# Attention's output pairs spread over fifteen places of the shared expert's first chunk, the gate folded into the projection weights, and the first products moved into attention's end

### What does this kernel compute?

```python
h = _layernorm(x, axis=-1) * (1 + ca) + sa
# attn: per head softmax(q k^T / sqrt(32)) v, then
#   out = ctx @ Wproj.T + bproj
x = x + ga * _L0_attn_ref(h, ...)
h = _layernorm(x, axis=-1) * (1 + cb) + sb
# ffn:
probs = jax.nn.softmax(h @ Wr, axis=-1)
topw, topi = jax.lax.top_k(probs, 4)              # weights over their sum
shared = silu(h @ Wsg) * (h @ Wsu) @ Wsd * sigmoid(h @ Wse)
# slot of a token in its expert by a running count; beyond 64 it is dropped
# y_pair = expert(h)[slot] * weight
x = x + gb * (shared + sum of y_pair)
```

### What was edited?

All buffers of `finish` are now reserved up front, in memory that attention uses too, where attention's own buffers leave room or have been used for the last time. In attention's last pair of heads VectorE multiplies the projection weights by ga of batch 0 and splits them, and does the same to the bias; ga of batch 1 is multiplied in as well, and the weights are switched to it at place 7 of the first chunk. The first tiles of the context and of x are loaded there, and the first three of four blocks of pair 0's products are taken at attention's very end. The last normalisation is done in two halves, and the block no longer waits for the last context stores. In `finish` the gate's product is gone, x is added straight from PSUM into the loaded tile of x, pair 2 is projected at places 0 to 2 of the chunk, and each pair's work is spread over places -1 to 14 counted from its own start, so that three pairs overlap. GpSimd takes the reciprocal root three pairs ahead rather than two. The routed experts start one place earlier, and the last combining lies at place 131 rather than 132, ahead of the last shared sum.

```diff
--- before.py
+++ after.py
...
+def reserve(nc, part):
+    late = {}
+    def take(stack, name, shape, dt=F32):
+        late[name] = stack.enter_context(nc.sbuf_tensor(name, shape, dt))
+    with ExitStack() as middle, ExitStack() as after:
+        def mid(name, shape, dt=F32):
+            take(middle, name, shape, dt)
+        mid("wp_h", [P, KT, D], F32R)
+        mid("wp_l", [P, KT, D], F32R)
+        mid("ct", [P, 2, KT, P])
+        mid("ct_h", [P, 2, KT, P], F32R)
+        mid("ct_l", [P, 2, KT, P], F32R)
...
+        keep("h2h", [P, KT, T], F32R)
+        keep("h2l", [P, KT, T], F32R)
...
+    late["wp_raw"] = part[:].rearrange("p h s -> p (h s)").rearrange("p (k n) -> p k n", k=KT).bitcast(F32)
+    return late
...
+        wg = h2[:, 0:2].rearrange("p a r n -> p (a r) n")
+        ga = h2[:, 2]
+        bias_in, bias_g = (late["h2t"][:, n].rearrange("p k n -> p (k n)") for n in range(2))
+        bp, sel = late["bp"], late["sel"]
...
+            def first_ct(u):
+                for r in range(2):
+                    eng.dma_start(ct[HN * (u % 4):HN * (u % 4 + 1), r, KT - 1], cnorm[0:HN, r * P:(r + 1) * P])\
+                        .then_inc(s_ct[r], 16)
+            def load_late():
+                eng.wait_ge(s_stk, 16 * (MOVES * PAIRS - 8))
+                eng.dma_start(part[:].rearrange("p h s -> p (h s)").bitcast(F32),
+                              wproj.rearrange("p k n -> p (k n)")).then_inc(s_wp, 16)
+                eng.wait_ge(s_proj, 2 * PAIRS)
+                for b in range(B):
+                    eng.dma_start(ga[:, b], mod_rows[0][b:b + 1, :].to_broadcast([P, D])).then_inc(s_ga, 16)
+                eng.dma_start(bias_in, bproj.to_broadcast([P, D])).then_inc(s_bp, 16)
+                eng.dma_start(late["cb_t"][:], mod_rows[2][0:1, :].to_broadcast([P, D])).then_inc(ready["cb_sb_loaded"], 16)
+                eng.dma_start(late["sb_t"][:], mod_rows[1][0:1, :].to_broadcast([P, D])).then_inc(ready["cb_sb_loaded"], 16)
+                eng.dma_start(late["wrse"][:], wr_se).then_inc(ready["router_loaded"], 16)
+                eng.wait_ge(s_cst, 16 * GROUPS * (PAIRS - 3))
+                for r in range(2):
+                    eng.dma_start(x1[:, r], x_rows[r * P:(r + 1) * P, :]).then_inc(s_x1l[r], 16)
+                    eng.dma_start(ct[:, r, 0:KT - 1], ctx_v[:, 0:KT - 1, r * P:(r + 1) * P]).then_inc(s_ct[r], 16)
             load_w(1)
...
                 if u == PAIRS - 2:
-                    eng.wait_ge(s_stk, 16 * (MOVES * PAIRS - 8))
-                    eng.dma_start(part[:].rearrange("p h s -> p (h s)").bitcast(F32),
-                                  wproj.rearrange("p k n -> p (k n)")).then_inc(s_wp, 16)
+                    load_late()
...
+                if u == PAIRS - 1:
+                    eng.wait_ge(s_fold, 3 * KT + KT)
+                    for r in range(2):
+                        eng.dma_start(h2[:, 2, r], x_rows[(2 + r) * P:(3 + r) * P, :]).then_inc(s_x1l[r], 16)
+                    eng.wait_ge(s_cst, 16 * GROUPS * (PAIRS - 2))
+                    for r in range(2):
+                        eng.dma_start(ct[0:2 * HN, r, KT - 1], ctx_v[0:2 * HN, KT - 1, r * P:(r + 1) * P])\
+                            .then_inc(s_ct[r], 16)
+            store_ctx(PAIRS - 2)
+            first_ct(PAIRS - 2)
+            eng.wait_ge(s_cn, PAIRS)
+            first_ct(PAIRS - 1)
+            eng.wait_ge(s_cn, PAIRS + 1)
+            store_ctx(PAIRS - 1)
             eng.wait_ge(s_wp, 16)
+            eng.wait_ge(s_ga, 16 * B)
+            eng.wait_ge(s_bp, 16)
...
+            eng.wait_ge(s_used, len(order))
+            eng.wait_ge(s_pre, 2)
+            eng.wait_ge(s_fold, 3 * KT)
+            for r in range(2):
+                for k in range(KT - 1):
+                    for m, (a, w) in enumerate(((ct_h, wp_h), (ct_h, wp_l), (ct_l, wp_h))):
+                        eng.matmul(late[f"ps_acc{r}"][:], a[:, r, k, :], w[:, k, :],
+                                   start=(k == 0 and m == 0), stop=False)
...
+            def fold():
+                eng.wait_ge(s_wp, 16)
+                eng.wait_ge(s_ga, 16 * B)
+                for k in range(KT):
+                    eng.tensor_tensor(wg[:, k], wp_raw[:, k], ga[:, 0], ALU.mult).then_inc(s_fold, 1)
+                for k in range(KT):
+                    eng.wait_ge(s_fold, k + 1)
+                    eng.tensor_copy(wp_h[:, k], wg[:, k]).then_inc(s_fold, 1)
+                for k in range(KT):
+                    eng.wait_ge(s_fold, KT + k + 1)
+                    eng.tensor_tensor(wp_l[:, k], wg[:, k], wp_h[:, k].bitcast(F32), ALU.subtract).then_inc(s_fold, 1)
+                eng.memset(sel[:].bitcast(F32), 0.0).then_inc(s_bias, 1)
+                eng.wait_ge(s_bp, 16)
+                for b in range(B):
+                    rows = slice(2 * HN * b, 2 * HN * (b + 1))
+                    eng.tensor_tensor(bias_g[rows], bias_in[rows], ga[rows, b], ALU.mult).then_inc(s_bias, 1)
+                for k in range(KT):
+                    eng.tensor_tensor(wp_raw[:, k], wp_raw[:, k], ga[:, 1], ALU.mult).then_inc(s_fold, 1)
+                eng.wait_ge(s_bias, 3)
+                eng.tensor_copy(bias_in.bitcast(F32R), bias_g).then_inc(s_bias, 1)
+                for b in range(B):
+                    q = 2 * HN * b
+                    eng.memset(sel[q:q + 1, b].bitcast(F32), 1.0)
+                    eng.memset(sel[q + HN:q + HN + 1, b].bitcast(F32), 1.0)
+                    eng.tensor_copy(bp[q:q + HN], bias_g[q:q + HN]).then_inc(s_bias, 1)
+                eng.wait_ge(s_bias, 4)
+                for b in range(B):
+                    q = 2 * HN * b + HN
+                    eng.tensor_tensor(bp[q:q + HN], bias_g[q:q + HN], bias_in[q:q + HN], ALU.subtract)\
+                        .then_inc(s_bias, 1)
+            def split_first_ct():
+                for r in range(2):
+                    eng.wait_ge(s_ct[r], 16)
+                    eng.tensor_copy(ct_h[:, r, 0:KT - 1], ct[:, r, 0:KT - 1]).then_inc(s_bias, 1)
+                for r in range(2):
+                    eng.wait_ge(s_bias, 9 + r)
+                    eng.tensor_tensor(ct_l[:, r, 0:KT - 1], ct[:, r, 0:KT - 1],
+                                      ct_h[:, r, 0:KT - 1].bitcast(F32), ALU.subtract).then_inc(s_pre, 1)
...
+                    if u == PAIRS - 1 and kt == 0:
+                        fold()
                     if kt == 4 and u >= 1:
                         inverse(u - 1)
+                    if u == PAIRS - 1 and kt == 5:
+                        split_first_ct()
...
-            eng.reciprocal(rsum[:], ps_o[:, 1]).then_inc(s_rs, 1)
-            eng.wait_ge(s_rs, PAIRS)
-            eng.tensor_tensor(cnorm[:], ps_o[:, 0], rsum[:], ALU.mult).then_inc(s_cn, 1)
-def finish(nc, x, wp_raw, bproj, wr_se, mod_rows, ctx_t, wsh, wgu, wd_a, wd_b, x1_d, res_d, xe_d, ye_d, ident, out):
+            for r in range(2):
+                eng.wait_ge(s_ct[r], 48)
+            for half in range(2):
+                cols = slice(2 * P * half, 2 * P * (half + 1))
+                eng.reciprocal(rsum[:, cols], ps_o[:, 1, cols]).then_inc(s_rs, 1)
+                eng.wait_ge(s_rs, PAIRS + half)
+                eng.tensor_tensor(cnorm[:, cols], ps_o[:, 0, cols], rsum[:, cols], ALU.mult).then_inc(s_cn, 1)
...
-    SLOT0, SLOT_LEN = 3, 5
-    ROUTE_END = PTS * FT
-    STARTS = [41 + (54 * e) // 15 for e in range(E // 2)]
+    SLOT_LEN = 5
+    SWITCH = 7
+    TAIL = 34
+    STARTS = [40 + (54 * e) // 15 for e in range(E // 2)]
     GOT = 4
     REST = TT - QC
     LAST = PTS * FT * (CH - 1)
     STEPS = 14
-    ROWS = 3
-    LATE = 1
-    BR = 64
-    HALF_AT = [LAST + 4 + (30 * h) // (2 * TT) for h in range(2 * TT)]
+    ROWS = H2_ROWS
+    HALF_AT = [LAST + 3 + (30 * h) // (2 * TT) for h in range(2 * TT)]
     assert STARTS[-1] + 3 < LAST
-    def slot_at(g):
-        k, part = divmod(g - SLOT0, SLOT_LEN)
-        return (k + 2, "a.b.c"[part]) if g >= SLOT0 and k < PR - 2 else (None, None)
+    def pairs_at(g, t):
+        return [n for n in range(PR) if SLOT_LEN * (n - 2) - 1 + t == g]
+    def first_route_at(g):
+        return [PR - 1] if g == TAIL else [n for n in pairs_at(g, 12) if n < PR - 1]
+    def positions_at(g):
+        return [PR - 1] if g == TAIL + 1 else [n for n in pairs_at(g, 14) if n < PR - 1]
...
+        def x_buf(i, r):
+            return h2[:, 2, r] if i == 1 else x1[:, r]
...
+            eng.wait_ge(s_ctx, 16 * 2 * (S // HALF) * PAIRS)
+            load_shared(0)
             for r in range(2):
                 load_ct(1, r)
-            load_table(2, 0, cb_t, s_cs)
-            load_table(1, 0, sb_t, s_cs)
-            load_shared(0)
-            eng.dma_start(wrse[:], wr_se).then_inc(s_wr, 16)
-            for i in range(2):
-                for r in range(2):
-                    load_ct(i + 2, r) if i == 0 else None
-                    store_x1(i, r)
-                    load_xt(i + 1, r)
-                load_shared(1) if i == 0 else None
```

(278 more changed lines are left out.)

290 lines of the change are left out of this document (112 added, 178 removed).

### What does the profiler show before the change?

The page is one execution under the profiler, slowest core; times in us unless marked ns, Lnnn a source line. Parts: engine busy times, 40 slices in busy tenths (PEclk is TensorE's granted clock), DMA queues, the critical chain, the costliest instruction groups (busy, mean ns, idle before and its releaser), DMA issues.

```text
span 1362.2 us, 17373 instructions
## 1 busy us (share of the span) xinstructions
PE 1242.7 (91%) x6120; PEld 766.3 (56%) x6120; DVE 753.5 (55%) x1368; ACT 544.2 (40%) x927; POOL 527.0 (39%) x341
## 2 busy tenths in 40 slices
PE   5989999999999999999569888797999999998885
PEld 2765555555555555544147666675666666666674
DVE  6517666666666666664268656672222422224797
ACT  2520555555555555556424332241222222222331
POOL 2131466666666666567403333250000000015672
PEclk8995999999999999999879899898999999999898
DMA  7622222223222322221155623248878798856551
GB/s 254 217 63 62 61 68 70 71 72 70 70 70 70 71 71 64 63 69 51 48 179 181 206 79 114 94 181 309 324 295 320 301 368 319 305 206 205 197 174 43
DMA packets 79234, 206.14 MB, mean 151 GB/s; under 512 B 22792, under 2 KB 31624, under 8 KB 74284
## 3 DMA queue, kind: packets, MB, share of 16 engines
q1 hardware_dynamic: 68524, 195.54, 43.3%
q0 software_dynamic: 10624, 9.50, 2.4%
HBM read 163.51 MB, written 41.16 MB: 150 GB/s over the span
## 4 chain that ended last, share of the span: by engine, by line
PE 28%; DVE 9%; issue 4%; DMA 4%; POOL 3%; ACT 1%; SPq 1%; DVEq 0%; POOLq 0%; ACTq 0%
PE ps_acc L1401 5%; PE ps_up L1387 5%; PE ps_gate L1387 5%; PE ps_b L1436 3%; POOL xe_d L1291 3%; PE ps_a L1422 3%; PE ps_b L1422 2%; PE ps_a L1334 2%; DVE part L1727 2%; DVE ws_l L1720 1%; DMA ws_raw<-in_wsh 1%; DVE part L1739 1%; DVE part L1758 1%; DMA res_d<-res 1%; DVE res L1762 1%
## 5 line engine op out<-in xcount | busy, mean ns | idle before, releaser
L619 POOL TENSOR_TENSOR acc<-probs 128x1024 f32<-128x1024 f32 x126 | 298.3, 2387 | 189.5 <-PE ps_o L713 186.4
L818 DVE TENSOR_REDUCE mx<-ps_s 128x1 f32<-128x512 f32 x512 | 317.3, 684 | 89.1 <-PE ps_s L665 87.6
L793 ACT ACTIVATE probs<-ps_t 128x512 f32<-128x512 f32 x512 | 271.2, 599 | 143.5 <-PE ps_t L683 126.7
L665 PE MATMUL ps_s<-stack 96*128 96x512 f32 x512 | 220.7, 454 | 5.3 <-issue 4.0
L683 PE MATMUL ps_t<-stack 98*128 98x512 f32 x512 | 206.8, 415 | 3.0 <-ACT probs L793 3.0
L665 PEld LDWEIGHTS ps_s<-stack 96*128 96x128 f32 x512 | 98.2, 196 | 102.4 <-DVE mx L818 62.3
L694 PE MATMUL ps_o<-probs,v_all 128*32 128x512 f32 x1024 | 136.4, 605 | 0.0
L683 PEld LDWEIGHTS ps_t<-stack 98*128 98x128 f32 x512 | 96.4, 190 | 69.7 <-ACT probs L793 41.3
L1720 DVE TENSOR_TENSOR ws_l<-ws_raw,ws_h 128x1536 fp32r<-128x1536 f32 x44 | 77.3, 1757 | 103.3 <-ACT ws_h L1513 103.2
L1291 POOL DMA_INDIRECT xe_d<-h,slot_i x64 | 72.4, 1131 | 118.1 <-DVE slot_i L1716 101.0
L1305 POOL MEMSET e_gu<- 128x4096 f32 x1 | 3.5, 3531 | 283.8 <-PE ps_b L1422 283.8
(11 more groups left out here) (217 smaller groups left out, 1980.9 us busy)
## 6 DMA issues: line engine op xcount, KB each, us to landing
e_gu<-in_wgu SPq DMA_DIRECT2D x16, 2816.0 KB, 10.3
ws_raw<-in_wsh SPq DMA_DIRECT2D x44, 768.0 KB, 6.7
stack<-part SPq DMA_DIRECT2D x184, 128.0 KB, 2.4
e_da<-in_wd_a SPq DMA_DIRECT2D x16, 1024.0 KB, 6.0
e_db<-in_wd_b SPq DMA_DIRECT2D x16, 384.0 KB, 7.4
x_sb<-in_x SPq DMA_DIRECT2D x16, 256.0 KB, 4.6
wm<-in_wmod SPq DMA_DIRECT2D x4, 1024.0 KB, 6.8
xe_d<-zero SPq DMA_DIRECT2D x16, 256.0 KB, 8.9
```

The costliest lines, as they stand in the source:

```text
L619: eng.tensor_tensor(acc[:, hd, :], old, new, ALU.add).then_inc(s_add[hd], 1)
L665: eng.matmul(bank(what), stack[0:STACK, u % SLOTS3, hd, qt * P:(qt + 1) * P], stack[0:STACK, u % SLOTS3, 2 + hd, cc * HALF:(cc + 1) * HALF ...
L793: eng.activation(probs[:, (QT * u + kt) % RING, hd, cc * HALF:(cc + 1) * HALF], ps_t[tile % BANKS][:], ACT.Exp, scale=SCALE).then_inc(s_ex, 1)
L818: eng.tensor_reduce(mx[:, u % 2, at, cc:cc + 1], bank(("S", u, m)), AX.X, ALU.max)\
```

### How fast was the old version?

| | us |
|---|---|
| median of 3 runs (lowest to highest) | 1366.22 (1365.3 to 1368.19) |
| the profiled execution's own time | 1363.89 |
| span of its profile | 1362.2 |

### What was predicted before the run?

TensorE was taken to bound the kernel, with three stretches in which it isn't fed. Gains of 15 (passage), 22 (chunk), 2 (clock) and 2 (end), less 1 for contention, sum to 40 us: 1326 us, range 1311 to 1342.

### What happened to the run time?

Change in run time: -3.0%.

The changed kernel takes 1327.74 us (median; 1326.75 to 1329.02) against 1366.76 us for the kernel before in the same comparison: a ratio of 0.9704, 95% interval 0.9682 to 0.9726, or 39 us less. The span of the profiled execution fell from 1362.2 to 1325.0 us.

| event (us from the start of the span) | before | after |
|---|---|---|
| VectorE's inverse of pair 6's sums | 650.2 | 669.9 |
| last normalisation of attention starts | 668.0 | 680.6 |
| first instruction of `finish` | 675.5 | 687.2 |
| first gate product of the shared expert | 722.6 | 714.1 |
| first shared sum, behind the first chunk | 909.0 | 872.8 |

A forecast was written before the change was run, and what follows sets the result against it.

The forecast's parts named there:

- the passage from attention: From attention to the shared expert: first gate product near 701 us, 22 us earlier; net 15 after pair 2's projection moves.
- contention: Attention's last pair: some 15 us of VectorE folding beside busy GpSimd and TensorE costs perhaps 1 us.
- the first chunk: Shared expert's first chunk: TensorE idle time mostly removed, some 9 us left; 22 us gained, and 2 from the clock.
- the clock: First chunk: a TensorE clock above 0.95 gains 2 us.
- the projection of the third pair of tiles: Pair 2's projection, some 6.5 us, moves from the passage into the first chunk.
- 31 us of idle time: First chunk: 217.40 us hold 185.99 us of TensorE work, leaving 31 us idle.
- waits on split context tiles: First chunk: waits on ct_l, 17.4 us in four, stand behind GpSimd's reciprocal root, itself behind a pair's scatter.
- The end: Kernel's end: the last combining, 2 us of VectorE, goes into the 4.59 us of the last down products; 2 us gained.
- The way to the other side: Denser chunk order makes engines wait, giving back the first two gains; folding delays attention's last normalisation 5 us: 1370 us; slower 0.04.

### Why the prediction came out right, and which of its steps did not

The forecast was 1326 us, and 1327.74 us was measured, 39 us less than the kernel before. That the total is so close is luck: the passage from attention was forecast 12.5 us too good (22 us less 1 of contention; 8.5 measured) and the first chunk 10 us too small (17.5 us net; 27.7 measured), and the two cancelled.

**Main cause, the first chunk.** The forecast was 24 us from the shared expert's first chunk (22 from idle time, 2 from the clock), against 6.5 us of the projection of the third pair of tiles moved into it. Measured, the chunk went from 186.4 to 158.7 us, 27.7 us with that projection inside, or some 34 without it. Of these, 24.1 us are TensorE's idle time in it, which fell from 25.9 to 1.8 us. This is the main cause of the 39 us. The other 10 are busy time, which fell by 3.6 us with 6 us of products added; by an estimate the clock, up from 0.95 to 0.99, accounts for some 7 of them (0.04 of 160.5 us over 0.95), and the rest stays open.

The gain needs two parts of the change together: the spreading of a pair's work over fifteen places, in which three pairs overlap, and the reciprocal root taken three pairs ahead in GpSimd's queue. With the changed kernel and only GpSimd's old order put back, the time was 1378.3 us, 12 above the kernel before, with VectorE waiting 53.2 us in five times behind the scatters. With the kernel before and only GpSimd's new order it was 1357.0 us, with a third of the chunk's gain. That VectorE lost sixteen gate products adds little: with a product put back in each place the kernel took 1330.7 us, 3 us more. No run took back the spread with the new order kept, so its share is what these runs leave over.

The forecast had named both parts and sized the idle time nearly right (22 for 24.1 us), but by two misses that cancel: its 31 us of idle time had been read over a stretch that reached past the chunk, which had 25.9, and it left 9 where 1.8 were left. What it undersized is the busy time given back, 10 us for 2. It also had the cause of the waits on split context tiles mostly wrong. It said that they stood behind GpSimd's reciprocal root, and this behind a pair's scatter. In the kernel before VectorE waited for that root only 6.2 us in five times, while TensorE waited 18.6 us in four for the splits. With GpSimd's new order alone VectorE never waited for the root, and TensorE still waited 17.0 us for the splits, for 22.3 over the same stretch before. Where such a wait was followed, the split stood in VectorE's queue behind the chain of another pair, 7 us from its gate product to its scaling. The root became costly only where the spread was there and the new order was not.

On the clock: the granted clock of the first chunk was 0.88 where TensorE idled 41.4 us in it (GpSimd's old order), 0.95 with 25.9 us and 0.99 with 1.8. These are means over stretches at two levels. In the kernel before it was 0.50, that is 1.2 GHz, from 684 to 688 us, behind an idle time of 16.7 us, and 1.00 (2.4 GHz) from 690 to 700 us. In the changed kernel the products of the second pair of tiles started 0.43 us apart at 699.6 us and 0.23 us apart at 701.4.

**The passage from attention, mis-sized.** The forecast put the first gate product of the shared expert 22 us earlier, at 701 us; it came at 714.1, 8.5 us earlier. The step that failed is one of the cost: 15 us of folding (the weights and the bias times the gate, and their splits) on VectorE were to cost "perhaps 1 us" of contention in attention's last pair of heads, where VectorE was idle and GpSimd busy with adds. The fold took 33.7 us. Standing ahead of the inverse of the last pair of heads but one (pair 6), it moved this from 650.2 to 669.9 us, and the last normalisation from 668.0 to 680.6 us. Two runs show it. With the inverse ahead of half of the fold the last normalisation started at 673.8 us and the kernel took 1319.8 us, 7.9 less; the first gate product then came at 707.3 us, still 6 behind the forecast, and where these lie was not followed. With the fold placed behind attention's last products, where GpSimd adds nothing, its instructions took 13.8 us. So 20 us of the 33.7 were VectorE waiting for GpSimd, and the estimate of 15 us for the work itself was good.

That wait is not a shared speed but goes by whole instructions: beside GpSimd's adds of 2.39 us a 128x512 difference took between 0.68 and 2.87 us, and a product of one column between 0.15 and 2.22 us, the longest ending together with an add. The Trainium skill, "SBUF — State Buffer" (section "SBUF: two separate sides"), says that VectorE and GpSimd share a port pair of SBUF as an exclusive lock: a VectorE instruction in a 2-port mode, or one with two SBUF inputs beside a GpSimd instruction that reads SBUF, and the GpSimd instruction take it in turn, each for its whole length, the other being fully blocked. The trace agrees: 2.87 less 0.68 is 2.19 us, nearly one add of GpSimd. The forecast had read GpSimd's 26.02 busy us of 34.60 and drawn only 1 us from it.

**The end, right.** The forecast was 2 us from moving the last combining, 2 us of VectorE behind the last sums, into the 4.59 us of the last down products; there it ended 2.6 us before the first sum. From the start of those products to the end it took 15.4 us before and 13.2 after, 2.2 less. Another 1.2 us were lost between the chunk and the last down products, which the forecast did not have. Which wait they are is open: there TensorE's longest were 9.0 us (for gu_l, the low part of the gated hidden rows) and 5.3 us (for an expert's hidden rows) before and 14.9 us (for ws_l, the low part of the shared weights) after, and the one for the experts' tokens grew from 1.8 to 4.0 us.

**The way to the other side** was that a denser order makes engines wait at every place, and that the folding delays attention's last normalisation by 5 us. The first did not come about as the change is written, but the run with GpSimd's old order shows how near it lay: in each of five pairs one instruction of 0.75 us stood behind a scatter, and the kernel took 50 us more. The second did, with 12.6 us.

### What carries over to other kernels?

When work of several items is overlapped in in-order queues, move the one short instruction that others wait for (here a reciprocal root) ahead of long work of an earlier item at the same time. Here the move alone gave a third of the gain, and the overlap without it a loss. Before blaming a short instruction for a wait, read how long its own waiter waits for it (here 6.2 us) beside the wait to be explained (18.6 us). Idle time of VectorE beside a GpSimd busy with adds is not free: count for each of its instructions with two inputs in SBUF up to a whole GpSimd instruction (the fold took 33.7 us for 13.8), and put what others wait for (here an inverse of 0.25 us) ahead of such filling work. A forecast that hits its total is still to be checked stretch by stretch, between the same events in both traces.

### What did the runs show of the hardware that was not expected?

Beside GpSimd's adds VectorE's waiting goes by instructions, not by elements: a product of 128x1 took 0.146 us at the least and 2.217 us at the most, one of 128x512 0.68 and 2.87 us. Copies from SBUF to SBUF waited too: four of 128x512 took 3.60 us beside the adds and 1.42 us without. Reductions that read PSUM did not: all 512 of attention's took 0.68 to 0.69 us, beside the same adds. Leaving out eight products that had taken 16.4 us shortened the sequence by only 4.5 us. GpSimd's adds were lengthened too, from 2.39 us in the middle to 2.85 us at the longest. The eight transfers by which GpSimd scatters a pair start mostly 1.28 us apart, some 10 us for a pair, and hold up whatever stands behind them in its queue.
